# Attention scores from two 12-bit parts in halves of the array, and row maxima of two heads per VectorE instruction in layer 1

## The chip, the cores and the metric

One NeuronCore of a Trainium2 chip runs the whole program in one launch. The metric is the device time of that launch in microseconds (us): the median of the runs of one kernel. Where a stage is looked at, times are taken from one profiled execution.

## What is computed

The reference runs two pre-norm transformer layers over 16 sequences of 512 positions and 128 features, in float32:

```python
x = x + attn0(layernorm(x))    # 16 heads of 8 dims, causal mask, softmax, projection
x = x + moe(layernorm(x))      # 8 experts, the best 2 per row, exact gelu
x = x + attn1(layernorm(x))    # 16 heads of 8 dims, no mask, no projection
x = x + ffn_fp4(layernorm(x))  # silu(gate) * up, inputs and weights rounded to blockwise FP4

scores = einsum('bhtd,bhsd->bhts', q, k) / sqrt(8)
probs  = softmax(scores)       # exp(scores - row maximum) / row sum
attn   = einsum('bhts,bhsd->bhtd', probs, v)
```

A head has only 8 dimensions, so a score is a product over 8 terms, and its rounding must be near that of float32, since the FP4 rounding and the choice of experts behind it turn small differences into large ones.

## The kernel before

The program has four stages: attention of layer 0 (`attention`), routing, the experts, and `layer_one`, which runs the attention and the FP4 feed-forward of layer 1 together. A batch is one sequence. Its 16 heads are handled in G = 4 groups of HG = 4, and its 512 positions in TT = 4 tiles of 128. One group and one tile make a quad; a batch has 16.

*Stacks.* TensorE multiplies bf16 in one pass, so GpSimd splits q and k into three bf16 parts each (`split`: cast, subtract, cast, subtract; lines 449 to 456 in layer 0, 1739 to 1745 in layer 1). SyncE (SP) writes the parts to a scratch in memory and reads them back as stacks (`stack`): 3 x 3 x 8 = 72 rows per head, so that one matmul over these rows sums all nine products of parts. Per group that is six copies, three for q and three for k.

*Two passes over the scores.* The first (`scores_for_max`, L518 and L1862) computes scores with queries on the partitions and 96 rows of the stacks; VectorE takes each row's maximum (`take_max`, L702 with the causal mask added, L2094 without). GpSimd splits the maxima into three parts (`split_max`), TensorE turns them, ScalarE copies them out, and SP writes them into three more rows of the q stack (`max_out`), which meet rows of -1 in the k stack. The second pass (`scores_for_exp`, L531 and L1872) computes scores minus maximum, keys on the partitions, over all 128 rows; in layer 0 a second matmul (L534) adds the mask in the diagonal tile. ScalarE takes the exponential (L621, L2003), and `probs_v` (L547, L1884) multiplies with v, the four heads of a quad side by side in four column strips of the array, into `pv_bank`. It is issued in the middle of the following quad and waits for all four exponentials. The first pass runs ahead of the second, by one batch in layer 0 and by AHEAD = 9 quads in layer 1.

*Order.* Every engine runs its own program in order. In layer 0, per quad, TensorE issues for heads 0 to 3 the score for the exponential, its mask, then the score for the maximum, with `probs_v` of the quad before after head 1; at the end of the quad comes one use of the shared bank `misc` (`use_misc`: the transposes of x, of the maxima, of the output and of the attention rows, the projections of q, k, v and the output). Three banks rotate for maxima, three for exponentials. In layer 1 a slot has the same order; work in the MIDDLE table (transposes) follows `probs_v`, work in the END table (projections, gate, up, down) follows head 3. Maxima, `out` and `up` share a ring of S_BANKS = 3 banks that VectorE reads, all else a ring of T_BANKS = 4 that ScalarE reads (class `Uses`). A matmul waits until the bank's last use has been read.

## Time and profile before

| | before |
|---|---|
| median of 3 runs | 2488.23 us |
| lowest, highest run | 2487.95, 2495.49 us |
| the profiled execution, its span | 2507.41 us, 2505.6 us |
| PE, DVE, ACT, POOL busy | 83%, 66%, 55%, 41% |
| granted TensorE clock, mean | 0.921 |

PE is TensorE's matmuls, PEld its weight loads, DVE VectorE, ACT ScalarE, POOL GpSimd, SPq the queue of DMA issues on SP. "L1872" is line 1872 of the kernel before. Matmuls are pipelined and the profile models their ends: the distance between the starts of two matmuls says how long the first held the array, the duration in the row does not. A granted clock of 1.00 is 2.4 GHz, 0.50 is 1.2 GHz.

### The profile page before, as it was taken

To read this page: it belongs to the slowest core of one execution; us is meant where nothing else is said; L and a number is where in the kernel's file an instruction comes from. 1 tells how busy PE (TensorE), PEld (TensorE's weight loads), DVE (VectorE), ACT (ScalarE), POOL (GpSimd) and SP (SyncE) were. 2 spreads that over 40 slices of the span, in tenths; PEclk is the share of its full clock that TensorE was granted. 3 is DMA by queue.
4 is the path that set the end of the run, shared out by engine and by line. 5 is a ranking of instruction groups with operands and counts; after the bars stand their busy time and mean duration, and the time that the engine had idled before them with its cause. 6 is when DMAs were issued, how large, how long until landed. Compare 5 with 4: busy or idle time off the path is not lost. (4 is left out here: it accounts for less than half of the span.)

```text
span 2505.6 us, 44983 instructions
## 1 busy us (share of the span) xinstructions
PE 2080.6 (83%) x13629; PEld 1110.6 (44%) x13794; DVE 1658.2 (66%) x4906; ACT 1382.4 (55%) x3057; POOL 1025.8 (41%) x1681
## 2 busy tenths in 40 slices
PE   2899999999996444599974998889899898989984
PEld 1345545555553344599961333333333333333333
DVE  3778878888882634222113887888887787888864
ACT  0466656666664001244430776666767676767773
POOL 5333333323311676100016655556555556554322
PEclk9899989999998555799985999999999999999997
DMA  5222221222210111455532221122112122121100
GB/s 166 69 79 65 74 79 57 88 68 81 75 53 18 39 45 43 118 144 142 141 100 67 73 70 51 52 65 65 53 54 64 46 64 57 52 63 56 56 6 13
DMA packets 154206, 173.61 MB, mean 69 GB/s; under 512 B 38440, under 2 KB 122096, under 8 KB 153840
## 3 DMA queue, kind: packets, MB, share of 16 engines
q1 hardware_dynamic: 144320, 153.33, 20.6%
q0 software_dynamic: 8192, 16.79, 2.4%
q8 instruction: 114, 1.87, 0.3%
q14 instruction: 124, 1.02, 0.1%
q10 hardware_dynamic: 1456, 0.60, 0.1%
HBM read 119.78 MB, written 49.28 MB: 67 GB/s over the span
## 5 line engine op out<-in xcount | busy, mean ns | idle before, releaser
L2094 DVE TENSOR_REDUCE l_rowmax<-bank 128x1 f32<-128x512 f32 x1024 | 643.4, 682 | 139.3 <-PE bank L1862 127.3
L2003 ACT ACTIVATE l_probs<-bank 128x512 f32<-128x512 f32 x1024 | 549.9, 605 | 147.3 <-PE bank L1872 135.5
L702 DVE CUSTOM_DVE_ANT_0 bank<-bank,mask_rows_q 128x512 f32<-128x512 f32 (+3 forms) x1024 | 478.3, 518 | 152.2 <-PE bank L518 146.2
L621 ACT ACTIVATE l_probs<-bank 128x512 f32<-128x512 f32 (+3 forms) x1024 | 403.0, 440 | 239.3 <-PE bank L534 229.9
L1862 PE MATMUL bank<-k_stack,q_stack 96*128 96x512 bf16 x1024 | 397.6, 390 | 84.6 <-DVE l_rowmax L2094 51.9
L1872 PE MATMUL bank<-q_stack,k_stack 128*128 128x512 bf16 x923 | 352.0, 385 | 9.2 <-ACT l_hqT L2037 7.0
L518 PE MATMUL bank<-k_stack,q_stack 96*128 96x512 bf16 (+3 forms) x1024 | 312.5, 313 | 45.4 <-DMA k_stack<-scratch 36.6
L1884 PE MATMUL bank<-l_probs,v_aug 128*32 128x512 f32 x2048 | 275.4, 610 | 32.5 <-ACT l_probs L2003 27.1
L531 PE MATMUL bank<-q_stack,k_stack 128*128 128x384 bf16 (+3 forms) x960 | 280.8, 301 | 1.1 <-ACT l_probs L621 1.0
L534 PE MATMUL bank<-mask_rows_k,ident_bf 128*128 128x128 bf16 x1024 | 218.3, 220 | 12.0 <-DVE l_rowmax L702 6.8
L1872 PEld LDWEIGHTS bank<-q_stack,k_stack 128*128 128x128 bf16 x1024 | 99.6, 98 | 262.9 <-ACT l_probs L2003 156.8
L1862 PEld LDWEIGHTS bank<-k_stack,q_stack 96*128 96x128 bf16 x1024 | 100.3, 98 | 250.4 <-DVE l_rowmax L2094 149.2
L1483 ACT ACTIVATE experts_hT<-bank,experts_b 128x256 f32<-128x256 f32 x288 | 118.3, 470 | 155.9 <-PE bank L1455 155.9
L547 PE MATMUL bank<-l_probs,v_aug 128*32 128x512 f32 (+3 forms) x2048 | 191.6, 446 | 7.8 <-ACT l_oT L661 7.3
L469 POOL CAST l_rowmax_parts<-l_rowmax 128x16 bf16<-128x16 f32 x64 | 12.7, 198 | 442.0 <-DVE l_rowmax L702 442.0
L1502 DVE COPY experts_y<-bank 128x256 f32<-128x256 f32 x72 | 30.6, 425 | 212.9 <-PE bank L1468 212.9
L531 PEld LDWEIGHTS bank<-q_stack,k_stack 128*128 128x128 bf16 x1024 | 100.5, 98 | 157.0 <-ACT l_probs L621 126.9
L518 PEld LDWEIGHTS bank<-k_stack,q_stack 96*128 96x128 bf16 x1024 | 100.8, 99 | 122.0 <-DMA k_stack<-scratch 43.0
L1053 POOL DMA_INDIRECT rows_in<-route_xn,route_slot x128 | 125.3, 979 | 60.9 <-issue 36.9
L702 DVE DVE_READ_ACCUMULATOR2_ANT l_rowmax<- 128x1 f32 x1024 | 144.8, 141 | 0.0
L1686 POOL DMA_INDIRECT l_chosen_rows<-rows_out,l_slot_now x128 | 125.8, 983 | 41.4 <-issue 35.3
L1468 PEld LDWEIGHTS bank<-w,experts_hT 128*128 128x128 f32 x1152 | 139.8, 192 | 3.7
(271 smaller groups left out, 3243.8 us busy)
## 6 DMA issues: line engine op xcount, KB each, us to landing
q_stack<-scratch SPq DMA_DIRECT2D x384, 96.0 KB
k_stack<-scratch SPq DMA_DIRECT2D x384, 96.0 KB
experts_w<-in_w SPq DMA_DIRECT2D x72, 256.0 KB, 2.5
scratch<-l_q_parts SPq DMA_DIRECT2D x32, 384.0 KB, 2.7
scratch<-l_k_parts SPq DMA_DIRECT2D x32, 384.0 KB, 3.3
experts_rows<-rows_in SPq DMA_DIRECT2D x72, 128.0 KB, 2.2
rows_out<-experts_y SPq DMA_DIRECT2D x72, 128.0 KB, 2.1
q_stack<-l_rowmaxT SPq DMA_DIRECT2D x384, 4.0 KB, 2.3
```

The source lines that it names most:

```text
L518: nc.tensor.matmul(bank[:, 0:keys(t)], q_stack[n % 2][0:MAXROW, h, t * P:(t + 1) * P], k_stack[n % 2][0:MAXROW, h, 0:keys(t)], start=True, ...
L531: last = nc.tensor.matmul(bank[:, first(t):S], k_stack[n % 2][:, h, t * P:(t + 1) * P], q_stack[n % 2][:, h, first(t):S], start=True, stop ...
L534: last = nc.tensor.matmul(bank[:, first(t):first(t) + P], ident_bf[:, :], m["mask_rows_k"][:, :], start=False, stop=True)
L547: last = nc.tensor.matmul(pv_bank[j * VW:(j + 1) * VW, first(t):S], v_aug[n % 2][:, t, g * HG + j, :], probs[:, (quad * HG + j) % PSLOTS, ...
L621: nc.scalar.activation(probs[:, u % PSLOTS, c0:S], st_bank[bank_of(u)[0]][:, c0:S], ACT.Exp, scale=SCALE).then_inc(exp_done, 1)
L702: nc.vector.tensor_tensor_reduce(scores, scores, m["mask_rows_q"][:, S - keys(t):S], 1.0, LOWEST, ALU.add, ALU.max, rowmax[:, g % 2, c:c + ...
L1468: last = nc.tensor.matmul(y_bank[n % 2][:, s * E:(s + 1) * E], hT[n % 2][:, c, s * P:(s + 1) * P], m["w2"][:, e, c, :], start=c == 0, stop ...
L1862: nc.tensor.matmul(bank[:, :], q_stack[b % 2][0:MAXROW, h_, t * P:(t + 1) * P], k_stack[b % 2][0:MAXROW, h_, :], start=True, stop=True).th ...
L1872: nc.tensor.matmul(bank[:, :], k_stack[b % 2][:, h_, t * P:(t + 1) * P], q_stack[b % 2][:, h_, :], start=True, stop=True).then_inc(t_mm, 1)
L1884: last = nc.tensor.matmul(pv_bank[j * VW:(j + 1) * VW, :], v_aug[b % 2][:, t, g * HG + j, :], probs[:, (a * HG + j) % PSLOTS, :], start=t ...
L2003: nc.scalar.activation(probs[:, (a * HG + j) % PSLOTS, :], bank[:, :], ACT.Exp, scale=SCALE).then_inc(t_read, 1)
L2094: nc.vector.tensor_reduce(rowmax[:, g % 2, c:c + 1], bank[:, :], X_AXIS, ALU.max).then_inc(s_read, 1)
```

## The change

q, k and the maxima are split into two parts instead of three, as float32r values: the high part is the value rounded by a copy to that type, the low part the rest. A head's stack then has 2 x 2 x 8 = 32 rows, one row for a zero (so that the first pass uses 33 rows) and two rows for the maximum (35 in the second pass), and two heads stand above each other in the 128 partitions: heads 0 and 2 of a group from partition 0, heads 1 and 3 from partition 64 (`stacked_rows`). The stacks are four-byte, with half the number of heads per partition. A group takes eight stack copies of 64 KB and four copies of maxima instead of six of 96 KB and three. GpSimd's splits have two steps instead of four. The maxima are turned as float32.

TensorE issues scores by pairs of heads: both for the exponential, in layer 0 four mask matmuls of 64 columns for the two (from 64 rows each), then both for the maximum. In layer 0 `misc` work moves from the end of a quad to the middle of the next one, behind `probs_v`; ScalarE and VectorE read it before their third head there. In layer 1 the maxima, `out` and `up` use two pairs of adjacent banks, and one reduction takes the maxima of two heads; the ring that ScalarE reads has three banks instead of four; gate and up are issued as two gates, two ups, twice.

```diff
-PARTS = 3
-STACK = PARTS * PARTS * D
-MAXROW = 96
+PARTS = 2
+HALF = P // 2
+SLAB = PARTS * D
+ZEROROW = PARTS * SLAB
+MAXROW = ZEROROW + 1
+STACK_DMAS = 8
+MAX_DMAS = 2 * PARTS
 SCALE = float(D) ** -0.5
-MINUS_ONES = -(1.0 + 0xBF80 * 2.0 ** -23)
 MASKED = -1e30
 LOWEST = -3.4028234663852886e38
...
+def stacked_rows(stack, j, g, end):
+
+    low = HALF * (j % 2)
+    return stack[low:low + end, 2 * g + j // 2, :].bitcast(F32R)
+
+
+def stack_parts(sp, stacks, scratch, g, stacked):
+
+    for which, stack in enumerate(stacks):
+        for half in range(2):
+            heads = (g * HG + 2 * half) * S
+            for i in range(PARTS):
+                low = HALF * half + i * SLAB
+                first, step = (i, 0) if which == 0 else (0, P * S)
+                src = bass.AP(scratch.tensor, (which * PARTS + first) * P * S + heads, [[step, PARTS], [H * S, D], [1, 2 * S]])
+                sp.dma_start(stack[low:low + SLAB, 2 * g:2 * g + 2, :].rearrange("p h t -> p (h t)"), src).then_inc(stacked, 16)
+
+
+def stack_max(sp, stack, rowmaxT, g, max_rows):
+
+    for half in range(2):
+        for i in range(PARTS):
+            row = HALF * half + MAXROW + i
+            src = (2 * i + half) * 2 * TT
+            sp.dma_start(stack[row:row + 1, 2 * g:2 * g + 2, :].rearrange("p h (t q) -> p (h t) q", q=P),
+                         rowmaxT[src:src + 2 * TT, :]).then_inc(max_rows, 16)
+
+
...
+            fill(nc.vector, m["k_stack"][0], -1.0)
+            fill(nc.vector, m["q_stack"][0], 0.0)
+            nc.vector.memset(m["rowmax_parts"][:, :], 0.0).then_inc(filled, 1)
...
                     pool.wait_ge(parts_out, value(32 * b))
-                held(pool, b)
-                nc.gpsimd.tensor_scalar(parts[:, 0, :], f[:, :], 1.0, 0.0, ALU.mult, ALU.add).then_inc(split_step, 1)
-                pool.wait_ge(split_step, value(base + 1))
-                nc.gpsimd.tensor_tensor(f[:, :], f[:, :], parts[:, 0, :], ALU.subtract).then_inc(split_step, 1)
-                pool.wait_ge(split_step, value(base + 2))
-                held(pool, b)
-                nc.gpsimd.tensor_scalar(parts[:, 1, :], f[:, :], 1.0, 0.0, ALU.mult, ALU.add).then_inc(split_step, 1)
-                pool.wait_ge(split_step, value(base + 3))
-                nc.gpsimd.tensor_tensor(parts[:, 2, :], f[:, :], parts[:, 1, :], ALU.subtract).then_inc(split_step, 1)
+                nc.gpsimd.tensor_copy(parts[:, 0, :].bitcast(F32R), f[:, :]).then_inc(split_step, 1)
+                pool.wait_ge(split_step, value(4 * b + 2 * which + 1))
+                nc.gpsimd.tensor_tensor(parts[:, 1, :], f[:, :], parts[:, 0, :], ALU.subtract).then_inc(split_step, 1)
...
-                                            start=False, stop=True)
-                last.then_inc(st_mm, 1)
+                q, k = (stacked_rows(stacks[n % 2], j, g, ZEROROW + 1) for stacks in (q_stack, k_stack))
+                nc.tensor.matmul(bank[:, 0:keys(t)], q[:, t * P:(t + 1) * P], k[:, 0:keys(t)], start=True, stop=True).then_inc(s_mm, 1)
+
+            def scores_for_exp(b, n, g, t, pair):
+
+                banks = []
+                for j in pair:
+                    bank, taken = bank_of((g * TT + t) * HG + j)
+                    banks.append(st_bank[bank])
+                    if t == 0 and j == 0:
+                        pe.wait_ge(max_rows, value(16 * MAX_DMAS * (b * G + g + 1)))
+                    if n > 0 or taken > 0:
+                        pe.wait_ge(exp_done, value(UNITS * b + taken))
+                    q, k = (stacked_rows(stacks[n % 2], j, g, MAXROW + PARTS) for stacks in (q_stack, k_stack))
+                    nc.tensor.matmul(banks[-1][:, first(t):S], k[:, t * P:(t + 1) * P], q[:, first(t):S], start=True, stop=False)
+                for queries in range(2):
+                    for j, bank in zip(pair, banks):
+                        rows = slice(HALF * (j % 2), HALF * (j % 2 + 1))
+                        c0 = first(t) + HALF * queries
+                        last = nc.tensor.matmul(bank[:, c0:c0 + HALF], m["mask_rows_k"][rows, 1 + queries - j % 2, :], ident_bf[rows, rows],
+                                                start=False, stop=queries == 1)
+                        if queries == 1:
+                            last.then_inc(st_mm, 1)
 
...
-                    for j in range(HG):
-                        if j == HG // 2:
+                    for pair in ((0, 1), (2, 3)):
+                        if pair[0]:
                             if quad and r["e"]:
                                 probs_v(i, n, quad - 1)
                             if not quad and r["f"]:
                                 probs_v(i - 1, n - 1, QUADS - 1)
+                            if quad and (use := misc_use(quad - 1, i, r)):
+                                if before := previous_use(quad - 1, i, n):
+                                    read, count = misc_read(before)
+                                    pe.wait_ge(read, value(count))
+                                use_misc(use, misc_use(quad - 1, n, r)[1])
                         if r["e"]:
-                            scores_for_exp(i, n, g, t, j)
+                            scores_for_exp(i, n, g, t, pair)
                         if r["s"]:
-                            scores_for_max(i + 1, n + 1, g, t, j)
-                    use = misc_use(quad, i, r)
-                    if use:
-                        if before := previous_use(quad, i, n):
-                            read, count = misc_read(before)
-                            pe.wait_ge(read, value(count))
-                        use_misc(use, misc_use(quad, n, r)[1])
+                            for j in pair:
+                                scores_for_max(i + 1, n + 1, g, t, j)
 
             bodies(pe, body)
 
...
                         exp(i, n, quad, 0)
+                        exp(i, n, quad, 1)
                     if quad:
                         if use := misc_use(quad - 1, i, r):
                             read_misc(use, misc_use(quad - 1, n, r)[1])
                     if r["e"]:
-                        for j in range(1, HG):
-                            exp(i, n, quad, j)
+                        exp(i, n, quad, 2)
+                        exp(i, n, quad, 3)
                     if quad % TT == 0 and quad and r["e"]:
                         take_out(i, n, quad // TT - 1)
...
-                    if r["s"]:
-                        for j in range(HG):
+                    for j in range(HG):
+                        if quad and j == HG // 2 and (use := misc_use(quad - 1, i, r)):
+                            read_misc(use, misc_use(quad - 1, n, r)[1])
+                        if r["s"]:
                             take_max(i + 1, n + 1, quad, j)
-                    if use := misc_use(quad, i, r):
-                        read_misc(use, misc_use(quad, n, r)[1])
...
-S_BANKS = 3
-T_BANKS = 4
+S_PAIRS = 2
+T_BANKS = 3
 AHEAD = 9
...
-    END = [("v", 0, 0), ("qk", 0, -9), ("qk", 1, -8)]
-    for t in range(TT):
-        END += [("gate", t, F + 33)] + ([("up", t - 1, F + 33)] if t else [])
-    END += [("up", TT - 1, F + 33), ("down", 0, F + 45), ("down", 1, F + 53)]
+    END = [("v", 0, 0), ("qk", 0, -9), ("qk", 1, -8)] + [("gate", t, F + 33) for t in range(2)] + [("up", 0, F + 33)] + [
+        ("gate", t, F + 33) for t in range(2, TT)] + [("up", 1, F + 33), ("down", 0, F + 45), ("down", 1, F + 53)]
...
+                    pe.wait_ge(stacked[g], 16 * STACK_DMAS * (b + 1))
+                key, half = ("max", a, j // 2), j % 2
+                pair = s_pairs[at[key] % S_PAIRS] if half else s_pair(key)
                 t = TT - 1 - t
-                nc.tensor.matmul(bank[:, :], q_stack[b % 2][0:MAXROW, h_, t * P:(t + 1) * P],
-                                 k_stack[b % 2][0:MAXROW, h_, :], start=True, stop=True).then_inc(s_mm, 1)
+                q, k = (stacked_rows(stacks[b % 2], j, g, ZEROROW + 1) for stacks in (q_stack, k_stack))
+                last = nc.tensor.matmul(pair[:, half * S:(half + 1) * S], q[:, t * P:(t + 1) * P], k, start=True, stop=True)
+                if half:
+                    last.then_inc(s_mm, 1)
...
-                    if e is not None:
-                        scores_for_exp(e, j)
-                    if a is not None:
-                        scores_for_max(a, j)
+                    for j in pair:
+                        if e is not None:
+                            scores_for_exp(e, j)
+                    for j in pair:
+                        if a is not None:
+                            scores_for_max(a, j)
...
+            def take_max(a, half):
                 b, quad = divmod(a, QUADS)
                 g, t = divmod(quad, TT)
-                bank = written(("max", a, j))
-                if t == 0 and j == 0 and b * G + g >= 2:
-                    dve.wait_ge(rowmax_step, 4 * (b * G + g - 1))
-                c = j * TT + TT - 1 - t
...
+                if t == 0 and half == 0 and b * G + g >= 2:
+                    dve.wait_ge(rowmax_step, 2 * (b * G + g - 1))
+                largest = rowmax[:, g % 2, :].rearrange("p (i n) -> p i n", i=2)[:, :, half * TT + TT - 1 - t]
+                nc.vector.tensor_reduce(largest, pair[:, :].rearrange("p (i k) -> p i k", i=2), X_AXIS, ALU.max).then_inc(s_read, 1)
```

(`layer_one` gets the same split, stack and maximum copies; counts in waits and the layout of the weights' columns follow.)

## Rows read from the trace of the kernel before

**Rows 1.** The page: span, and busy time of each engine with its share.
```profile
span 2505.6 us, 44983 instructions
PE 2080.6 (83%) x13629; PEld 1110.6 (44%) x13794; DVE 1658.2 (66%) x4906; ACT 1382.4 (55%) x3057; POOL 1025.8 (41%) x1681
```
**Rows 2.** Two stretches, layers 0 and 1: length, busy PE PEld DVE ACT POOL, PEclk, DMA.
```profile
20.00:780.00 760.00, 686.81 (x5760) 362.43 (x5824) 569.99 (x2392) 460.07 (x1205) 235.80 (x528) 0.98 0.23 72
1340.00:2500.00 1160.00, 1015.46 (x5452) 406.61 (x5553) 903.42 (x1704) 775.83 (x1498) 594.49 (x908) 0.97 0.19 55
```
**Rows 3.** Timeline, layer 1, L1884 alone: start, length, engine, line, output<-inputs, count, [idle before].
```profile
2041.23 1.07 PE L1884 MATMUL bank<-l_probs,v_aug 128*32 128x512 f32 x8
...
2044.93 1.06 PE L1884 MATMUL bank<-l_probs,v_aug 128*32 128x512 f32 x8
...
2048.63 1.06 PE L1884 MATMUL bank<-l_probs,v_aug 128*32 128x512 f32 x8
...
2053.04 1.06 PE L1884 MATMUL bank<-l_probs,v_aug 128*32 128x512 f32 x8 [0.41 <-ACT l_probs L2003]
...
2060.62 1.07 PE L1884 MATMUL bank<-l_probs,v_aug 128*32 128x512 f32 x8
...
2072.39 1.06 PE L1884 MATMUL bank<-l_probs,v_aug 128*32 128x512 f32 x8
```
**Rows 4.** Timeline of layer 1, inside the slot that begins at 2041.23.
```profile
2042.23 0.39 PE L1872 MATMUL bank<-q_stack,k_stack 128*128 128x512 bf16 x1
2042.45 0.38 PE L1862 MATMUL bank<-k_stack,q_stack 96*128 96x512 bf16 x1
2042.65 1.09 ACT L2003 ACTIVATE l_probs<-bank 128x512 f32<-128x512 f32 x2 [0.83 <-PE bank L1872]
...
2043.11 1.02 PE L1898 MATMUL bank<-l_xnT,wqk 128*128 128x512 f32 x2
2043.97 0.38 PE L1872 MATMUL bank<-q_stack,k_stack 128*128 128x512 bf16 x1
```
**Rows 5.** Chain of work in order of time, layer 1, 2056 to 2080: start, length, what.
```profile
2061.45 2.39 DVE l_rowmax L2094 x4
...
2068.22 1.51 DVE l_hq L865
```
**Rows 6.** Groups of layer 0, 200 to 700 us: line, shapes, count, busy, mean, idle before.
```profile
L702 DVE CUSTOM_DVE_ANT_0 bank<-bank,mask_rows_q 128x512 f32<-128x512 f32 x182 | 122.9, 715 | 48.0 <-PE bank L518 46.5
```
**Rows 7.** Timeline of layer 0, from one probs_v to the next.
```profile
500.49 1.06 PE L547 MATMUL bank<-l_probs,v_aug 128*32 128x512 f32 x8
...
501.49 0.34 PE L531 MATMUL bank<-q_stack,k_stack 128*128 128x384 bf16 x1
...
501.92 1.37 ACT L621 ACTIVATE l_probs<-bank 128x384 f32<-128x384 f32 x3 [1.00 <-PE bank L534]
...
503.19 0.85 PE L547 MATMUL bank<-l_probs,v_aug 128*32 128x384 f32 x8
```
**Rows 8.** Waits of layer 0, 200 to 700 us: us in total, times, longest.
```profile
PE bank L518 <- DMA k_stack<-scratch: 11.3, 10, 2.5
```
**Rows 9.** Groups of layer 1, 1450 to 2450 us, two reductions of VectorE.
```profile
L2094 DVE TENSOR_REDUCE l_rowmax<-bank 128x1 f32<-128x512 f32 x902 | 567.8, 682 | 120.5 <-PE bank L1862 109.9 <-issue 10.0
...
L848 DVE TENSOR_REDUCE l_h_scales<-l_h 128x22 f32<-128x352 f32 x56 | 29.1, 520 | 1.9
```
**Rows 10.** Timeline of layer 0: transposes with four-byte weights, and narrow bf16 scores.
```profile
504.54 0.60 PE L576 MATMUL bank<-ident,l_oT 128*128 128x128 f32 x4
...
505.09 0.22 PE L518 MATMUL bank<-k_stack,q_stack 96*128 96x128 bf16 x1
...
505.15 0.22 PE L531 MATMUL bank<-q_stack,k_stack 128*128 128x128 bf16 x1
```
**Rows 11.** Timeline of the start: the first two of GpSimd's four steps of a split.
```profile
30.63 0.63 POOL L449 TENSOR_SCALAR l_q_parts<-l_q_f 128x512 bf16<-128x512 f32 x1 [4.80 <-ACT l_q_f L637]
31.34 1.15 POOL L451 TENSOR_TENSOR l_q_f<-l_q_f,l_q_parts 128x512 f32<-128x512 f32 x1
```

252 lines of the change are left out of this document (94 added, 158 removed).

## The prediction, made before the changed kernel was run

> **What bounds the kernel now.** The page comes first: TensorE is busy for 83% of the span, VectorE 66%, ScalarE 55% [rows 1]. These are means over stages, so the two attention stages are read alone, in the table of stretches: 760 us of layer 0 and 1160 us of layer 1, at a granted clock of 0.98 and 0.97, that is nearly always 2.4 GHz [rows 2]. The routing and the experts between them are not touched. TensorE shows 90% and 88% there, but modelled ends are in that, so starts have to be read.
>
> In layer 1 the loop is sixteen slots per batch, and the start of probs_v, once per slot, is its clock. Slots last 3.70, 3.70, 4.41 and 7.58 us, and the three after them 11.77 together [rows 3]; a batch comes to about 70. The timeline shows what fills a plain slot [rows 4]: probs_v holds TensorE for 1.00 us until the next score, eight scores follow 0.22 us apart, and then comes, where there is one, the work at the slot's end (the projection of q, 0.86). 1.00 + 8 x 0.22 + 0.86 + 0.10 to the next probs_v = 3.72: this slot is TensorE's, with nothing idle. The other row that matters is the first exponential: it begins 0.42 us after its score, two of them take 1.09, and probs_v waits for the last. That is a second chain through the same slot: 1.00 + 0.42 + 1.09 + 0.14 = 2.65 us.
>
> From the gate and up products on, the chain of work runs through VectorE for most of a third of the batch: four maxima in a row, 2.39 us, then 1.51 of the quantiser, and so on [rows 5]. There TensorE's time is worth little. In layer 0, 182 maxima of the widest kind in 500 us [rows 6] are 45.5 groups of four quads, so a group takes 11.0 us. From one probs_v to the next it goes 501.49 (scores) to 503.19 (probs_v) without a gap on TensorE that an exponential would explain [rows 7]; once per batch TensorE waits for k_stack, 1.1 us on average [rows 8].
>
> **The change part by part.** *Scores.* A score becomes one four-byte (float32r) matmul of 33 or 35 rows, and heads j and j+1 lie in the two halves of the array. No row shows such an instruction. From below, its 512 columns take what the bf16 score takes, 0.22 us [rows 4], and two heads take that together, so that eight scores cost 0.88 instead of 1.76. From above, its nearest four-byte row is the projection: 512 columns in 0.86 us as two records, 0.43 each [rows 4], and no overlap of heads: 3.44 us per slot. I take 0.22 and the overlap, because the projection needs several passes for full precision and the halves share neither rows nor banks. The Trainium skill, "FP8 and Floating Point Precision", section Matmul Precision, says that true FP32 makes four passes and that the reduced form reads four bytes and truncates them. The projection's 0.86 is four times 0.215, which agrees; by the page alone a score is 0.215, my lower end.
>
> *What that is worth in layer 1.* In the two slots that end with a projection the new path is 1.00 + 0.44 + 0.86 + 0.44 + 0.10, plus two added changes between halves and whole array, bounded by 0 and the 0.14 that the change into and out of probs_v costs (1.00 against 0.86 of streaming); I take 0.12 each: 3.08, above the other chain's 2.65. It saves 0.6 twice. One of the two slots with a down product (the other lies in VectorE's third) gives 0.6 as well, a plain slot only 2.85 - 2.65 = 0.2, since the exponentials then end last. In four slots the transposes stand between probs_v and the next scores; they are on both chains, and gain nothing but a change of mode: +0.12 each. Sum per batch: -1.2 - 0.6 - 0.2 + 0.5 = -1.5 us.
>
> *Maxima in pairs.* One maximum of 512 lasts 682 ns, one of 352 520 ns [rows 9], so 1.01 ns per element; in a row they come every 0.60 us (four in 2.39 [rows 5]). A pair of 1024 should come every 0.60 + 0.52 = 1.12 us instead of 1.20: 0.08 saved, at most 0.16 if the whole fixed part of 0.68 - 0.52 vanished, at worst nothing. Some 18 of the 32 pairs of a batch lie where VectorE ends last: -1.4 us. The up products taken in pairs start after the second gate: about +0.1. TensorE now waits for a pair until both of its heads are read; behind that wait stand the next probs_v and, through it, ScalarE, but the four banks of two pairs hold one maximum more than the three of today. The ring for exponentials loses one bank of four; the fourth score of a slot then waits for an exponential that ends at 1.96 us of 2.65, still in time. Layer 1: (-1.5 - 1.4 + 0.1) x 16 = -45 us.
>
> *Layer 0.* The scores shrink likewise, but a new order comes with it. The mask is added by four small matmuls per pair instead of one per head; and the shared bank's work (v, q, k, out, proj, the transposes) moves from the end of a quad to the middle of the next, right behind probs_v. There nothing covers it: the third and fourth scores come after it, their exponentials after them, and the next probs_v after those. Worked out for a group as that chain: probs_v 3.1 (0.86 of streaming for the full width, 2.1 for all four, and four times the 0.25 of gaps); four times 0.43 from score to exponential [rows 7], 0.05 for the later mask and 0.14 to probs_v, 2.5; two exponentials per quad, 0.54 and 0.46 for the wide ones [rows 4, 7] and by that line 1.6 for four widths, 3.2. That is 8.8. The moved work adds 1.9 (0.60 for the transposes [rows 10], a quarter of two 0.86 projections, v and proj of about 0.9 each, 0.5 each for two further sets of transposes, and 0.17 for the maxima), its changes of mode 0.3, and ScalarE reading four of the sixteen results ahead of the exponentials another 0.4 or so: 11.4 to 11.5 against 11.0 now. The wait for k_stack goes, since the split on GpSimd that feeds it drops from four steps to two, and is in the 11.0 only. I take +0.45 x 64 groups = +29 us. The bounds: if the moved work hides half, -0.5 per group, -32; if every step is exposed and the masks' eight weight loads also queue, +1.3, +83.
>
> *Queues.* Per group SP issues eight stack copies instead of six and four maximum rows instead of three. All run ahead of need except group 0 of a batch, whose copies start about 3 us sooner; without that cover the added issues would cost a microsecond per batch, 32 us in all. GpSimd's split loses a cast and a subtraction for each of q and k, 0.63 + 1.15 = 1.8 at most [rows 11]; that is exposed only while each layer fills: -3 us twice. The wider fills of the constants lie behind SP's issues and cost nothing.
>
> **Sum.** -45 + 29 - 6 = -22 us of the profiled 2505.6 span (2507.4 with what lies around it). That execution is 0.8% above the median of the runs, 2488.2; against the median it gives 2466.
>
> **The rivals.** *The moved work decides (slower).* If layer 0's middle of the quad costs +0.9 per group, which is the chain above with the 6% by which the measured group exceeds its own sum today (eight scores of each of four widths, 8 x 0.22 x 2.5 = 4.4, sixteen masks at 0.06, then 3.1 and 1.9: 10.4 against 11.0), that is +58, and if layer 1's slots save only the projections, 1.2 x 16 = 19, the kernel ends at 2488 + 58 - 19 - 6 = 2521. It decides from 0.8 per group on, where 64 groups eat 51 us. For it: in three quads of four today's work at the quad's end lies beside exponentials. Against: TensorE has half the scores left to do.
>
> *The halves don't overlap, or a pass takes 0.43 with overlap.* Then the pair costs 0.43 as before. Layer 1 keeps its TensorE path and pays the changes of mode, less VectorE's 1.3: about +14. In layer 0 both exponentials of a half quad come 0.25 later on average, 1.0 per group, on top of 0.45: 1.45 x 64 = +93. 2488 + 14 + 93 - 6 = 2589. The rows that speak for it: four transposes with four-byte weights take 0.60, 0.15 each, while narrow bf16 scores come every 0.06 [rows 10]; if two weight loads follow each other, a narrow pair takes 0.30 whatever its columns. The Trainium skill, "TensorE: Matmul & The Clock Gate", section Weight-path perf modes, keeps its fast weight load from FP32 and gives columns / 1.2 otherwise; estimated from it 107 ns each, 0.21 per pair, a narrow pair would sit between the two cases.
>
> *Much faster.* If the group of layer 0 is TensorE's even after the move, it falls by about a microsecond (half the scores' 4.3, less 0.9 for masks and modes, until VectorE's share ends last): -60; layer 1 gives -3.5 x 16 = -56: 2488 - 60 - 56 - 6 = 2366.
>
> *Neither overlap nor a short pass.* 8 x 0.21 more in each of 256 slots of layer 1 alone: +430, near 2920.
>
> **How the numbers follow.** The forecast's case 0.42 (2430 to 2500), much faster 0.19, the moved work decides 0.17, no overlap 0.16, neither 0.06. A measurement of this kernel tells 0.3%, 7.5 us, from no change. Faster by more: 0.32 + 0.19 = 0.51; within: 0.08 + 0.02 = 0.10; slower: the rest, 0.39. The range reaches from the fast case's upper part to the one without overlap, 2385 to 2600, and leaves out "neither" and half of "much faster", 0.16. Cases of both signs hold weight, so the likeliest one's own range, 2430 to 2500, stands beside it.
>
> **What would show it.** In layer 1, scores of two heads starting within 0.05 us of each other; the slots of the projections at 3.1 us; a pair of maxima every 1.12 us. In layer 0, work of the shared bank right behind probs_v with ScalarE idle in front of the third exponential, and the group at 11.4. Starts 0.22 or 0.43 apart within a pair would make the forecast wrong, as would a fallen granted clock.

## The result, and the profile after

| | before | after |
|---|---|---|
| median of the runs | 2491.13 us (10 runs) | 2973.93 us (10 runs) |
| ratio, 95% interval | | 1.1875 [1.1823, 1.1926] |
| the profiled execution | 2507.41 us | 2997.66 us |
| granted TensorE clock, mean | 0.921 | 0.720 |
| layer 0, first to last start of probs_v | 689.7 us | 1058.4 us |
| layer 1, the same | 1063.3 us | 1176.5 us |

The forecast was 2466 us, with a range to 2600. The kernel became 19% slower. Layer 0 lost 369 us and layer 1 lost 113: 482 of the 490 us between the two profiled executions (the one of the changed kernel is among its longer runs, which took 2931 to 3010 us). The page of the changed kernel (span, busy time by engine, then 40 slices of the span, a digit each):

```profile
span 2995.9 us, 46587 instructions
...
PE 2612.6 (87%) x14818; PEld 1429.7 (48%) x14818; DVE 1631.2 (54%) x4330; ACT 1394.7 (47%) x3057; POOL 862.0 (29%) x1296
...
PE   3899999999999996444999399999999999999995
...
PEclk9757557557655855556999657777877877877786
```

Against [rows 1], VectorE, ScalarE and GpSimd have smaller shares, and TensorE a larger one. The row PEclk tells why: 5 to 8 in most of the attention stages, where [rows 2] had 0.98 and 0.97. The table of stretches, as in [rows 2]: one of each layer, and two short ones of layer 0 (start, length, busy PE PEld DVE ACT POOL, PEclk, DMA):

```profile
100.00:800.00 700.00, 678.70 (x4532) 362.85 (x4532) 378.78 (x1569) 309.88 (x800) 100.76 (x217) 0.63 0.16 49
...
404.00:420.00 16.00, 16.00 (x93) 8.67 (x94) 7.52 (x32) 6.43 (x17) 1.10 (x3) 0.50 0.29 93
440.00:472.00 32.00, 30.01 (x289) 15.81 (x286) 21.69 (x95) 19.66 (x53) 5.04 (x10) 1.00 0.09 33
...
1700.00:2500.00 800.00, 735.21 (x3451) 315.34 (x3450) 549.79 (x707) 483.43 (x931) 360.02 (x495) 0.76 0.19 56
```

In 404 to 420 TensorE is busy for 16.00 of 16.00 us, and its clock stays at 0.50, that is 1.2 GHz. In the kernel before, a busy TensorE fell to 1.2 GHz behind a pause too, but rose again at once (same view of before, ahead of it a stretch of layer 1 for the experiments):

```profile
1400.00:2400.00 1000.00, 909.20 (x4933) 359.66 (x5027) 811.67 (x1535) 704.80 (x1362) 529.37 (x813) 0.99 0.20 57
...
312.00:316.00 4.00, 1.45 (x17) 0.75 (x18) 1.49 (x11) 1.33 (x5) 1.95 (x7) 0.94 0.49 133
316.00:320.00 4.00, 4.00 (x19) 1.69 (x18) 2.27 (x6) 1.58 (x3) 3.19 (x7) 0.50 0.25 86
320.00:324.00 4.00, 4.00 (x26) 2.42 (x25) 2.69 (x10) 1.67 (x4) 0.00 (x0) 0.71 0.45 131
324.00:328.00 4.00, 4.00 (x45) 2.44 (x43) 3.14 (x15) 2.78 (x9) 0.00 (x0) 1.00 0.37 107
```

In before it is at 2.4 GHz from 324 on, with TensorE as busy as in 404 to 420 of after. So busy time in the profile alone doesn't bring the clock back here. Now the timeline of after: four transposes at 1.2 and at 2.4 GHz, then in layer 1 a plain slot at 1.2 GHz, and one with a projection at 2.4 GHz:

```profile
413.35 1.12 PE L582 MATMUL bank<-ident,l_attn 128*128 128x128 f32 x4
...
454.91 0.65 PE L577 MATMUL bank<-ident,l_oT 128*128 128x128 f32 x4
...
2385.99 1.93 PE L1864 MATMUL bank<-l_probs,v_aug 128*32 128x512 f32 x8
...
2390.48 1.94 PE L1864 MATMUL bank<-l_probs,v_aug 128*32 128x512 f32 x8
...
2406.73 1.06 PE L1864 MATMUL bank<-l_probs,v_aug 128*32 128x512 f32 x8
...
2407.73 0.50 PE L1853 MATMUL bank<-q_stack,k_stack 35*128 35x512 f32 x2
...
2408.07 0.40 PE L1842 MATMUL pair<-k_stack,q_stack 33*128 33x512 f32 x2
...
2408.39 1.12 PE L1878 MATMUL bank<-l_xnT,wqk 128*128 128x512 f32 x2
...
2409.45 0.50 PE L1853 MATMUL bank<-q_stack,k_stack 35*128 35x512 f32 x2
...
2409.79 0.40 PE L1842 MATMUL pair<-k_stack,q_stack 33*128 33x512 f32 x2
...
2410.12 1.06 PE L1864 MATMUL bank<-l_probs,v_aug 128*32 128x512 f32 x8
```

The halves overlap as the change says: two scores of 512 columns are one row of 0.40 us together. But such a pair takes longer than the 0.22 of one bf16 score [rows 4]: from the pair for the exponential to the pair for the maximum it is 0.34 (2407.73 to 2408.07), and 0.32 more to the projection, which takes 1.06 instead of 0.86. So the slot lasts 3.39 us (2406.73 to 2410.12) instead of 3.70 [rows 3], where 3.08 was forecast. The plain slot, 2.85 us before, takes 4.49 at 1.2 GHz (2385.99 to 2390.48).

### The profile page after: what moved, and what is told of

The parts are those of the page before. It is cut to its first block and busy times, and to the rows that moved or that the text cites. A ratio compares the mean times of both kernels' runs of the same rounds, so it can differ in the third digit from the quotient of the medians.

```text
span 2995.9 us, 46587 instructions
## 1 busy us (share of the span) xinstructions
PE 2612.6 (87%) x14818; PEld 1429.7 (48%) x14818; DVE 1631.2 (54%) x4330; ACT 1394.7 (47%) x3057; POOL 862.0 (29%) x1296
## 5 line engine op out<-in xcount | busy, mean ns | idle before, releaser
L2078 DVE TENSOR_REDUCE l_rowmax<-pair 128x2 f32<-128x1024 f32 x512 | 618.4, 1221 | 256.4 <-PE pair L1842 234.3
L704 DVE CUSTOM_DVE_ANT_0 pair<-pair,mask_rows_q 128x512 f32<-128x512 f32 (+3 forms) x1024 | 477.3, 519 | 331.9 <-PE pair L518 331.7
L518 PE MATMUL pair<-k_stack,q_stack 33*128 33x512 f32 (+3 forms) x1024 | 381.1, 542 | 32.0 <-DMA k_stack<-scratch 20.6
L1853 PE MATMUL bank<-q_stack,k_stack 35*128 35x512 f32 x1024 | 387.0, 580 | 20.3 <-ACT l_probs L1987 16.3
L622 ACT ACTIVATE l_probs<-bank 128x384 f32<-128x384 f32 (+3 forms) x672 | 276.4, 437 | 224.5 <-PE pair L536 117.6
L1842 PE MATMUL pair<-k_stack,q_stack 33*128 33x512 f32 x1024 | 315.2, 512 | 58.6 <-DVE l_rowmax L2078 36.0
L1853 PEld LDWEIGHTS bank<-q_stack,k_stack 35*128 35x128 f32 x1024 | 154.6, 220 | 389.2 <-ACT l_probs L1987 199.1
L531 PE MATMUL bank<-q_stack,k_stack 35*128 35x384 f32 (+3 forms) x672 | 301.7, 530 | 9.4 <-ACT l_probs L622 9.4
L550 PE MATMUL bank<-l_probs,v_aug 128*32 128x512 f32 (+3 forms) x2048 | 288.9, 651 | 4.1 <-ACT l_oT L662 2.2
L518 PEld LDWEIGHTS pair<-k_stack,q_stack 33*128 33x128 f32 x1024 | 202.9, 266 | 59.8 <-DVE l_rowmax L704 24.6
L531 PEld LDWEIGHTS bank<-q_stack,k_stack 35*128 35x128 f32 x672 | 153.7, 258 | 148.6 <-issue 80.8
L531 PE MATMUL pair<-q_stack,k_stack 35*128 35x512 f32 (+3 forms) x352 | 185.0, 526 | 13.7 <-ACT l_probs L622 10.4
L1842 PEld LDWEIGHTS pair<-k_stack,q_stack 33*128 33x128 f32 x1024 | 140.9, 236 | 80.2 <-DVE l_rowmax L2078 47.2
```

The lines of the kernel that those rows point to most:

```text
L518: nc.tensor.matmul(bank[:, 0:keys(t)], q[:, t * P:(t + 1) * P], k[:, 0:keys(t)], start=True, stop=True).then_inc(s_mm, 1)
L531: nc.tensor.matmul(banks[-1][:, first(t):S], k[:, t * P:(t + 1) * P], q[:, first(t):S], start=True, stop=False)
L550: last = nc.tensor.matmul(pv_bank[j * VW:(j + 1) * VW, first(t):S], v_aug[n % 2][:, t, g * HG + j, :], probs[:, (quad * HG + j) % PSLOTS, ...
L622: nc.scalar.activation(probs[:, u % PSLOTS, c0:S], st_bank[bank_of(u)[0]][:, c0:S], ACT.Exp, scale=SCALE).then_inc(exp_done, 1)
L704: nc.vector.tensor_tensor_reduce(scores, scores, m["mask_rows_q"][:, S - keys(t):S], 1.0, LOWEST, ALU.add, ALU.max, rowmax[:, g % 2, c:c + ...
L1842: last = nc.tensor.matmul(pair[:, half * S:(half + 1) * S], q[:, t * P:(t + 1) * P], k, start=True, stop=True)
```

## Experiments

Three theories stood after this. **A:** matmuls over part of the array's rows don't hold the clock, however busy TensorE is. **B:** the four-byte type does it. **C:** TensorE now has too little to do. The runs are in groups by what they tell apart, with ratios against the kernel before, run on the same chip. Its median was 2485 to 2500 us on these chips, so a difference of some 15 us between runs of different groups tells nothing. Fences show the main lines of an edit, and `...` stands for lines left out.

### Rows or type

*Whole rows.* The changed kernel, with each score and mask over all 128 rows (a score is then a sum of two heads, and heads don't overlap).

```diff
 def stacked_rows(stack, j, g, end):
...
-    low = HALF * (j % 2)
-    return stack[low:low + end, 2 * g + j // 2, :].bitcast(F32R)
+    return stack[:, 2 * g + j // 2, :].bitcast(F32R)
...
```

> The changed kernel with every score and mask matmul over all 128 rows instead of one half (it computes the sum of two heads' scores, so its output is not the reference's; order, counts and types are those of the changed kernel, but two heads can no longer run side by side). Theory A (halves of the array do not hold TensorE's clock, however busy it is): granted clock at 0.95 or more in both attention stages, 2480 to 2600 us. Theory B (four-byte single-pass matmuls do not hold it): clock near 0.5 to 0.8 as in the changed kernel, over 3000 us. Theory C (TensorE simply has too little to do now): as A, since the scores take twice the time again; the next runs separate A from C.

Measured: 2656.83 us, 1.0643 [1.0563, 1.0724]. Stretches of both layers:

```profile
100.00:800.00 700.00, 679.47 (x5802) 414.52 (x5801) 484.19 (x2015) 395.50 (x1025) 129.61 (x279) 1.00 0.20 62
1700.00:2500.00 800.00, 751.19 (x3931) 410.29 (x3928) 613.37 (x805) 551.26 (x1058) 369.99 (x511) 0.99 0.19 57
```

The four-byte type holds the clock (1.00, 0.99): theory B falls. The kernel without overlap is 317 us faster than the one with it. Its time lies above the 2480 to 2600 us that theory A gave it.

*Halves in bf16.* The changed kernel with parts, maxima and stacks in bf16 (without the third parts, so that scores have 16 bits).

```diff
-    return stack[low:low + end, 2 * g + j // 2, :].bitcast(F32R)
+    return stack[low:low + end, 2 * g + j // 2, :]
...
-        qk_parts = [sb("q_parts", [P, PARTS, S]), sb("k_parts", [P, PARTS, S])]
+        qk_parts = [sb("q_parts", [P, PARTS, S], BF16), sb("k_parts", [P, PARTS, S], BF16)]
...
```

> The changed kernel with bf16 instead of float32r for parts, stacks and maxima, still two parts and still in halves of the array (it leaves out the third parts, so scores have 16 bits). Theory A (halves): granted clock as low as in the changed kernel, 2850 to 3000 us. Theory B (four-byte type): clock back to 0.97, 2420 to 2500 us. Theory C (too little to do): as A.

Measured: 2686.41 us, 1.0762 [1.0683, 1.0841].

```profile
100.00:800.00 700.00, 621.62 (x5570) 259.97 (x5570) 461.16 (x1940) 376.61 (x981) 123.04 (x273) 0.77 0.11 31
1700.00:2500.00 800.00, 709.08 (x4032) 242.07 (x4031) 628.32 (x812) 566.06 (x1093) 379.06 (x526) 0.88 0.12 35
```

The clock is low with bf16 too, 0.77 and 0.88 against 0.63 and 0.76 with four bytes, which again speaks against B. The loss is smaller than the 2850 to 3000 us of theory A, and why the clock is higher than with four-byte parts stays open. The run also tells what a pair costs. A slot with a projection, at 2.4 GHz:

```profile
1594.14 1.06 PE L1864 MATMUL bank<-l_probs,v_aug 128*32 128x512 f32 x8
1595.13 0.39 PE L1853 MATMUL bank<-q_stack,k_stack 35*128 35x512 bf16 x2
1595.36 0.38 PE L1842 MATMUL pair<-k_stack,q_stack 33*128 33x512 bf16 x2
1595.67 1.12 PE L1878 MATMUL bank<-l_xnT,wqk 128*128 128x512 f32 x2
1596.73 0.39 PE L1853 MATMUL bank<-q_stack,k_stack 35*128 35x512 bf16 x2
...
1597.27 1.06 PE L1864 MATMUL bank<-l_probs,v_aug 128*32 128x512 f32 x8
```

It lasts 3.13 us, near the forecast's 3.08: the first pair behind probs_v or the projection starts 0.23 ahead of the next in bf16 (1595.13 to 1595.36) and 0.34 in four bytes, while the step from a pair to the projection (0.31 against 0.32) and the projection (1.06) cost the same in both. It isn't the halves either: in the run with whole rows the first two four-byte scores behind probs_v start 0.34 apart, the following ones 0.23.

### Rows in the kernel before

*Both passes over 64 rows.* Nothing of the change; in layer 1 the scores use partitions 64 to 127 alone, one at a time, and leave out most products of parts.

```diff
-                nc.tensor.matmul(bank[:, :], q_stack[b % 2][0:MAXROW, h_, t * P:(t + 1) * P],
+                nc.tensor.matmul(bank[:, :], q_stack[b % 2][P // 2:P, h_, t * P:(t + 1) * P],
...
-                nc.tensor.matmul(bank[:, :], k_stack[b % 2][:, h_, t * P:(t + 1) * P],
+                nc.tensor.matmul(bank[:, :], k_stack[b % 2][P // 2:P, h_, t * P:(t + 1) * P],
...
```

> The kernel before, with the scores of layer 1 over partitions 64 to 127 only (64 rows of bf16, one half, never two at once; it leaves out most products of parts). Each score still takes 0.22 us, so TensorE has as much to do as before. Theory A (halves): the granted clock of layer 1 falls from 0.97 to 0.75 to 0.9 and the kernel takes 2550 to 2750 us. Theories B and C: clock 0.97, 2490 us within 20.

Measured: 2691.19 us, 1.0781 [1.0699, 1.0863]. Layer 0 stays (681.6 us), layer 1 goes from 1063 to 1242.

```profile
1400.00:2400.00 1000.00, 939.23 (x4245) 333.06 (x4238) 695.32 (x1305) 606.28 (x1149) 477.29 (x728) 0.83 0.18 50
```

The same columns, the same type, and TensorE busier than before (939 against 909 us): the scores use 64 rows, one half of the array, and the clock falls from 0.99 to 0.83, as theory A has it.

*Half of the columns.* The kernel before, with 256 of the 512 columns in layer 1's exponential pass, so that TensorE pauses more (the exponential reads these twice, and the other half of the queries is left out).

```diff
-                nc.tensor.matmul(bank[:, :], k_stack[b % 2][:, h_, t * P:(t + 1) * P],
-                                 q_stack[b % 2][:, h_, :], start=True, stop=True).then_inc(t_mm, 1)
+                nc.tensor.matmul(bank[:, 0:S // 2], k_stack[b % 2][:, h_, t * P:(t + 1) * P],
+                                 q_stack[b % 2][:, h_, 0:S // 2], start=True, stop=True).then_inc(t_mm, 1)
...
```

> The kernel before with the exponential's scores of layer 1 over 256 of the 512 columns (the exponential reads these twice; the other half of the keys is left out): TensorE works over whole rows but has 0.44 us less to do per slot, so that it pauses in the plain slots, as the halves make it pause in the changed kernel. Theory C (too little to do lowers the clock): layer 1's clock falls below 0.9 and the kernel takes 2550 us or more. Theory A (it is the halves): clock 0.95 or more, 2430 to 2490 us.

Measured: 2481.51 us, 0.9965 [0.9941, 0.9989].

```profile
1400.00:2400.00 1000.00, 878.43 (x5083) 364.22 (x5083) 821.13 (x1555) 718.11 (x1385) 530.99 (x821) 0.96 0.20 56
```

TensorE is less busy than in before (878 against 909 us), and the clock is at 0.96, not below 0.9: theory C falls as the main cause. The run shows one thing more: 1024 scores at half of 0.22 are 113 us less for TensorE in layer 1, and the time gains 10. That is what TensorE's score time was worth there, on the kernel before.

*Every second score over 64 rows,* and *both passes over 72 rows of the whole array* (the rows of the maxima left out), again in layer 1 of the kernel before:

```diff
-                nc.tensor.matmul(bank[:, :], q_stack[b % 2][0:MAXROW, h_, t * P:(t + 1) * P],
+                nc.tensor.matmul(bank[:, :], q_stack[b % 2][0:P // 2, h_, t * P:(t + 1) * P],
...
```

> The kernel before, and in its second layer only the max pass of the scores is taken over partitions 0 to 63 (the products of partitions 64 to 71 are left out, so the maxima are not the reference's); the exp pass and the first layer stay over the whole array. One score matmul in two is over half of the rows, never two at once. Theory A (matmuls over half of the rows don't hold the granted clock): the window 1400 to 2400 us shows a clock between the 0.84 of all scores over 64 rows and the 0.99 of none, and the time lies between 2540 and 2640 us, about half of the 200 us that all scores over 64 rows cost. Theory B (the type) or C (too little work for TensorE): the clock stays at 0.99 and the time at 2490 within 15 us.

```diff
...
-                nc.tensor.matmul(bank[:, :], k_stack[b % 2][:, h_, t * P:(t + 1) * P],
+                nc.tensor.matmul(bank[:, :], k_stack[b % 2][0:STACK, h_, t * P:(t + 1) * P],
...
```

> The kernel before, and in its second layer both passes of the scores are taken over partitions 0 to 71 of the whole array (the rows of the maxima are left out, so the result is not the reference's). 72 rows are hardly more than the 64 of the run in which the clock of this layer fell to 0.84 and the layer took 179 us longer, but the array isn't used in halves. Theory A1 (few rows in use lower the clock): the window 1400 to 2600 us shows 0.84 to 0.92 and the time is 2600 to 2680 us. Theory A2 (the use of the array in halves does it, by its clock and by its changes of mode): the clock stays at 0.98 or more and the time at 2491 within 12 us.

Measured: 2597.19 us, 1.0388 [1.035, 1.0427], for every second score; 2536.88 us, 1.0158 [1.0106, 1.021], for 72 rows. The stretch of the run with every second score over 64 rows:

```profile
1400.00:2400.00 1000.00, 952.75 (x4545) 337.58 (x4631) 766.95 (x1429) 679.22 (x1255) 509.76 (x779) 1.00 0.19 54
```

and its timeline:

```profile
2050.10 0.39 PE L1862 MATMUL bank<-k_stack,q_stack 64*128 64x512 bf16 x1
2050.42 0.39 PE L1872 MATMUL bank<-q_stack,k_stack 128*128 128x512 bf16 x1
2050.74 0.39 PE L1862 MATMUL bank<-k_stack,q_stack 64*128 64x512 bf16 x1
```

The stretch with 72 rows:

```profile
1400.00:2400.00 1000.00, 927.98 (x4843) 358.75 (x4842) 785.62 (x1492) 680.67 (x1309) 519.13 (x802) 0.94 0.20 56
```

For the later runs theory A was split: A1, few rows in use lower the clock, and A2, the use of the array in halves does it by itself. The first time lies in A's band and still refutes its expectation: the clock is 1.00. What it paid is the change between half and whole array: scores start 0.32 apart instead of 0.22 [rows 4], so 0.10 us per change. With 72 rows there is no such change, and the clock falls a little (0.94), by less than A1 said and more than A2. So in layer 1 of this kernel the clock is 0.99 with 96 and 128 rows, 1.00 with 64 and 128 in turn, 0.94 with 72, and 0.83 with 64 in both passes. The step from 72 to 64 is also the step into one half, and these runs don't tell the two apart; the next ones do.

### Giving the rows back

*An extra matmul over the whole array.* The changed kernel, with one more bf16 matmul of ones, 128 rows and 512 columns, ahead of each pair of exponential scores.

```diff
...
+                    if j == pair[0]:
+                        whole_array(nc, m, banks[-1])
...
```

> The changed kernel with one extra bf16 matmul of ones over the whole array, 512 columns, ahead of each pair of scores for the exponential, into the bank that the pair then overwrites: 0.22 us more of TensorE time per pair at 2.4 GHz, two pairs per quad, 512 quads, 220 us of added work. Theories A and C: the clock rises to 0.95 or more and the kernel gets faster in spite of the added work, 2500 to 2700 us. Theory B, or a clock that nothing but the change's own matmuls sets: clock as before, 3050 us or more.

Measured: 2804.72 us, 1.1236 [1.1115, 1.1357].

```profile
100.00:800.00 700.00, 665.69 (x5920) 347.41 (x6024) 472.41 (x1946) 384.35 (x987) 126.63 (x273) 0.99 0.19 62
1700.00:2500.00 800.00, 740.66 (x3839) 319.11 (x3908) 561.90 (x742) 511.12 (x965) 355.54 (x490) 0.88 0.17 52
```

1024 added matmuls that compute nothing, 225 us at 0.22 each, make the changed kernel 169 us faster, since layer 0's clock, 0.63 in the same stretch of the changed kernel, is 0.99 here. All of the gain is layer 0's (1058 to 872 us); layer 1, at 0.88, takes 1180, as without them. So the expectation of A and C is met in layer 0's clock only: the time is 105 us above its 2700.

*The exponential pass over 64 rows of its half,* the added rows zeros for q (k's stack holds -1 there); then *both passes,* 62 and 64 rows:

```diff
-                q, k = (stacked_rows(stacks[b % 2], j, g, MAXROW + PARTS) for stacks in (q_stack, k_stack))
+                q, k = (stacked_rows(stacks[b % 2], j, g, HALF) for stacks in (q_stack, k_stack))
...
```

> The changed kernel, and in both layers a score of the exp pass takes all 64 rows of its half instead of 35: the 29 added rows hold zeros for q, so the result is the same. Two heads then use 128 rows at a time. Theory A1 (few rows in use lower the clock): the clock of the first layer rises from about 0.63 to above 0.75, and the time falls below 2900 us. Theory A2 (the use in halves does it, however many rows): the clock stays as it was in the changed kernel, and the time at 2974 within 30 us.

```diff
-MAXROW = ZEROROW + 1
+MAXROW = HALF - PARTS
...
-                q, k = (stacked_rows(stacks[b % 2], j, g, ZEROROW + 1) for stacks in (q_stack, k_stack))
+                q, k = (stacked_rows(stacks[b % 2], j, g, MAXROW) for stacks in (q_stack, k_stack))
```

> The changed kernel, and in both layers the scores of the max pass take 62 rows of their half and those of the exp pass all 64 (the rows of the maxima move to 62 and 63, the rows between hold zeros for q); the result is the same. With the exp pass alone at 64 rows, time fell from 2974 to 2721 us. Theory A1 (few rows in use lower the clock): the clock of both layers is at 0.95 or more, and the time is what the forecast would have been with its clock: 2450 to 2540 us. Rival A2 (halves lower it in part, whatever their rows): the clock stays at the 0.86 and 0.92 that the run before had in its two layers, and the time at 2650 to 2721.

Measured: 2720.72 us, 1.0898 [1.0841, 1.0955], and 2657.21 us, 1.073 [1.0663, 1.0796]. The exponential pass alone:

```profile
100.00:700.00 600.00, 562.13 (x4673) 303.15 (x4671) 388.80 (x1623) 316.61 (x825) 102.12 (x220) 0.88 0.19 59
1700.00:2500.00 800.00, 719.50 (x3960) 320.31 (x3959) 619.15 (x814) 561.57 (x1072) 388.12 (x533) 0.93 0.19 58
```

The same stretches with both passes filled:

```profile
100.00:700.00 600.00, 548.82 (x5002) 297.32 (x5001) 412.33 (x1734) 338.82 (x883) 111.91 (x239) 0.95 0.19 62
1700.00:2500.00 800.00, 725.41 (x4107) 316.50 (x4100) 637.85 (x835) 580.20 (x1111) 384.93 (x531) 0.96 0.19 60
```

and from its timeline the start of probs_v (L550) at the head of a group of layer 0, at 2.4 GHz, of the next group and of the one four groups on, with the first of the moved work (L564, a projection):

```profile
332.75 1.06 PE L550 MATMUL bank<-l_probs,v_aug 128*32 128x512 f32 x8 [0.22 <-ACT l_oT L662]
333.74 1.12 PE L564 MATMUL bank<-l_xnT,wqk 128*128 128x512 f32 x2
...
345.14 1.06 PE L550 MATMUL bank<-l_probs,v_aug 128*32 128x512 f32 x8
...
382.47 1.07 PE L550 MATMUL bank<-l_probs,v_aug 128*32 128x512 f32 x8 [0.22 <-ACT l_oT L662]
```

Only rows that add zero to the scores were added (and the maxima put behind them), and the time falls by 253 and in all by 317 us; no other part of the kernel changed. That is the strongest evidence for theory A1: the halves are used as in the changed kernel, and only the rows in use differ. But while the clock is back at 0.95 and 0.96, as A1 said, the time isn't at its 2450 to 2540 us; it lies in the 2650 to 2721 of the rival. Layer 1 now takes 1047 us, 16 less than before; layer 0 takes 843, 153 more than before. There a group lasts 12.39 us at 2.4 GHz (332.75 to 345.14), and 12.43 on the mean of four (to 382.47), not 11.4 to 11.5.

### The order of layer 0, and the pairs

*The moved work alone,* on the kernel before: `use_misc` and its readers moved to the middle of the next quad. *Put back,* on the changed kernel. *Put back and rows filled.* In short form:

```diff
+                        if quad and j == HG // 2 and (use := misc_use(quad - 1, i, r)):
+                            read_misc(use, misc_use(quad - 1, n, r)[1])
...
-                    if use := misc_use(quad, i, r):
-                        read_misc(use, misc_use(quad, n, r)[1])
```

> The kernel before with one part of the change alone: in layer 0 the work of the shared bank moves from the end of a quad to the middle of the next, behind probs_v, on TensorE, ScalarE and VectorE (scores stay bf16 over whole rows, in the old order). The prediction's chain: the moved work stands where nothing covers it, +0.45 us per group of layer 0, +29 us (2515 to 2550 if every step is exposed); clock unchanged at 0.98. Rival: it is covered all the same, within 8 us of the kernel before.

> The changed kernel, and in its first layer the work that it moved behind the next quad's first probs_v is put back to the end of its own quad on TensorE, ScalarE and VectorE; the halves, the two parts and the second layer stay. The same move by itself cost the kernel before 54 us. If that price holds beside the halves: 2974 - 54 = 2920 us at that clock, and up to twice the 54 us (2866) where the first layer runs at 1.2 GHz; the granted clock stays low. Rival: the first layer is bound by TensorE at 1.2 GHz, which is busy without a pause, so where the work stands doesn't matter: 2974 within 20 us.

> The run with all 64 rows of each half in use, and layer 0's moved work put back to the end of its own quad on TensorE, ScalarE and VectorE. The move alone cost the kernel before 54 us, and putting it back under a low clock gave nothing that the time shows. If TensorE is at 2.4 GHz here, this run is 40 to 60 us below the run that it is built on; if the clock is still low, within 30 us of it or above.

| | time, us | ratio to before | layer 0, us |
|---|---|---|---|
| before, work moved | 2545.83 | 1.0211 [1.0193, 1.0228] | 738.1 |
| changed, put back | 3050.27 | 1.2227 [1.2159, 1.2295] | 1121.2 |
| changed, rows filled | 2657.21 | 1.073 [1.0663, 1.0796] | 842.5 |
| changed, rows filled, put back | 2592.31 | 1.0364 [1.0309, 1.0419] | 800.1 |

The move costs 54 us in the kernel before, 0.84 per group, and 65 us (2657 to 2592) in the changed kernel at a high clock, a little more than the 40 to 60 of the expectation. These two runs don't have the same clock in layer 0 (0.95 and 0.93), so groups at 2.4 GHz say more. Four of the run with rows filled and work put back:

```profile
491.12 1.07 PE L550 MATMUL bank<-l_probs,v_aug 128*32 128x512 f32 x8
...
536.20 1.07 PE L550 MATMUL bank<-l_probs,v_aug 128*32 128x512 f32 x8
```

That is 11.27 per group, against 12.43 with the work moved. At the low clock putting it back costs 76 us instead, a miss of both expectations. A stretch of layer 0 in that run (changed, put back):

```profile
500.00:700.00 200.00, 198.92 (x1215) 99.59 (x1214) 105.74 (x426) 79.69 (x211) 24.93 (x57) 1.00 0.16 49
```

and four transposes of its timeline there:

```profile
503.42 1.11 PE L582 MATMUL bank<-ident,l_attn 128*128 128x128 f32 x4
```

The granted clock reads 1.00, but the four transposes take 1.11 us, which is what they take at 0.50 (1.12 above), not the 0.65 of 2.4 GHz. So layer 0 ran at 1.2 GHz from end to end here, and the 1.00 can't be the level: the row of the page shows no change until the end of that layer, and the view apparently reads a stretch with no change ahead of it as full. The same holds for the start of the run with the exponential pass alone filled: up to 147 us its probs_v takes 1.93, as at 1.2 GHz above, so its 0.88 is nearer 0.84 (an estimate: 553 us at 0.87 and 47 at 0.50). Why this order never got back to 2.4 GHz, while the moved order did now and then, wasn't settled.

*The pairs of maxima alone,* on the kernel before (pairs of banks, three banks for ScalarE, gates and ups two by two):

```diff
-                nc.vector.tensor_reduce(rowmax[:, g % 2, c:c + 1], bank[:, :], X_AXIS, ALU.max).then_inc(s_read, 1)
+                largest = rowmax[:, g % 2, :].rearrange("p (j t) -> p j t", j=HG)[:, 2 * half:2 * half + 2, TT - 1 - t]
+                nc.vector.tensor_reduce(largest, pair[:, :].rearrange("p (i k) -> p i k", i=2), X_AXIS, ALU.max).then_inc(s_read, 1)
```

> The kernel before with the other part alone: in layer 1 two pairs of banks, one reduction for the maxima of two heads, scores issued by pairs, up products in pairs, three banks for ScalarE's ring; bf16 scores over whole rows. The prediction: a pair every 1.12 us instead of 1.20, -1.3 us per batch, about 2470 us, clock unchanged. Rival: TensorE waits longer for a pair than for a bank, or the third ScalarE bank is missed: 2490 to 2530.

Measured: 2492.84 us, 1.001 [0.9987, 1.0033]. The group of the pair reductions:

```profile
L2100 DVE TENSOR_REDUCE l_rowmax<-pair 128x2 f32<-128x1024 f32 x512 | 610.8, 1220 | 185.3 <-PE pair L1861 168.6 <-issue 16.3
```

A pair lasts 1220 ns against 2 x 682 [rows 9], and in a row pairs start 1.13 us apart, as forecast, so VectorE is relieved by 33 us, but it waits 169 us for TensorE to finish pairs, where in before, over the whole run, it was 127 for single banks:

```profile
L2094 DVE TENSOR_REDUCE l_rowmax<-bank 128x1 f32<-128x512 f32 x1024 | 643.4, 682 | 139.3 <-PE bank L1862 127.3 <-issue 11.6
```

No gain; 2470 was expected.

## Why the prediction was wrong

- **The step that failed** is the first sentence on the stages: "at a granted clock of 0.98 and 0.97, that is nearly always 2.4 GHz". Every duration of the sum came from these rows, and the sum took for granted that the new matmuls would be granted the same clock; it was 0.63 and 0.76. No rival carried a fall; it is named only in the last line of what would make the forecast wrong. Filling the rows gives back 216 us in layer 0 and 129 in layer 1 (stage lengths, 1058 to 843 and 1176 to 1047). What is left at 0.95 is another 50 us in layer 0 (64 groups of 12.39 are 793, the stage took 843). By this estimate about 395 of the 490 us are the clock.
- **Scores:** the overlap was right, "I take 0.22" was the mis-sized term of a slot. The first four-byte pair behind probs_v or a projection takes 0.34, not 0.22 (0.23 in bf16). The slot of 3.39 is 0.31 above the forecast, and 0.22 to 0.24 of that are its two such pairs. **The changes of mode** were taken at 0.24 a slot for the two added ones; the slot in bf16 shows 0.29 (3.13 against 2.84), so they were nearly right, and probs_v, 1.00 to the next score as before, pays no more than it did. So a slot gained 0.31 instead of 0.62, and layer 1 at the restored clock gained 16 us instead of 45. In layer 0, with rows filled, four-byte pairs of 128, 256 and 384 columns for the maxima start 0.15, 0.20 and 0.26 ahead of the next pair (from 340.53, 337.95 and 335.15): some 0.10 above their columns, at 0.055 per 128 [rows 4]. The weight load of a four-byte score has a row of 0.19 us (the prediction estimated 0.107), that of a bf16 score one of 0.10, and a load that is in part not hidden would look like this; no run isolates it. The prediction weighed weight loads only in a rival.
- **The pairs of maxima**, -1.4 us per batch: nothing measurable (2492.84 against 2491.78). Their price, 1.12 apart, was right (1.13); what was missed is that VectorE then waits for both banks.
- **Layer 0**, "I take +0.45 x 64 groups = +29 us": at 2.4 GHz a group is 12.39, so 793 against 690 before, +103, beyond the upper bound of 83. By stage lengths the moved work costs 48 us on the kernel before (738 against 690); at 2.4 GHz beside filled halves it is 12.43 against 11.27, 1.16 per group, 74 us, above the rival's 0.9 and far from 0.45. The other 30 or so belong to the rest of the change in layer 0 (halves, four masks per pair, heads by pairs), which was not taken apart by a run: with the work put back a group is still 11.27, against 10.8 before (690 by 64). An estimate of why the halves bring layer 0 no gain: they save 2.2 of the 4.4 us that the prediction gives to a group's scores, and sixteen pairs at 0.10 above their columns take 1.6 of it back, before masks and changes of mode. The wait for k_stack, which was said to go, fell from 36.6 to 20.6 us in the whole run.
- **The rival "the moved work decides"** named a real loss of the right size, 54 against 58 us, a tenth of what happened. "The halves don't overlap" was wrong as a mechanism: they do, and the run in which they don't (whole rows) is 317 us faster. It is also as fast as the one with overlap and filled rows (2656.83 and 2657.21), so the overlap as built brings nothing in sum even with most of the clock back.

No version that does all of the work beats the kernel before. A layer 0 of before with a filled layer 1 would have about the 16 us of the latter, by the stage lengths; it wasn't built.

## What to carry to other kernels

When an edit changes how many rows of the array its matmuls use, the granted clock is a term of the sum and a rival of its own, since all durations of the profile hold for the clock at which they were taken. If two small matmuls are to share the array, let them use all the rows of their halves, with zeros where there is no data: that cost nothing in a slot at 2.4 GHz here (3.39 us with and without) and gave 317 us (2973.93 to 2657.21). And count every boundary between halves and whole array, 0.10 to 0.15 us each here, and 0.1 for a four-byte pair behind other work, before counting the columns saved.

## What was unexpected of the hardware

- TensorE at 1.2 GHz while busy for 16.00 of 16.00 us, and at 1.2 GHz through some 1100 us of layer 0 in one run. The Trainium skill, "TensorE: Matmul & The Clock Gate", section "What's actually happening", has the clock follow how busy the array has been. The rows agree only if that isn't the profile's busy time: with 33 and 35 rows per half the clock was 0.63 and 0.76 in the two layers, with 62 and 64 it was 0.95 and 0.96, at the same columns.
- An unneeded matmul can pay: 225 us of added TensorE work, 169 us less time.
- A change between half and whole array costs about 0.10 us (0.32 against 0.22 between starts). The Trainium skill, "TensorEngine Tiling (Array Packing)", section "Key Properties", says that changing the tiling mode drains the engine; the trace agrees that the change has a price, and doesn't show what the time is spent on.
- Behind probs_v the first four-byte score of 512 columns, or pair of them in halves, takes 0.34 us to the next, the later ones 0.23; a bf16 pair takes 0.23 at once.
- The granted clock of a view can read 1.00 where the engine ran at 1.2 GHz: a row whose price at both levels is known (four transposes, 0.65 and 1.12 us) tells it. The Trainium skill, "TensorE: Matmul & The Clock Gate", section "Seeing it yourself", warns that the records of the clock aren't always to be trusted; the run with the work put back agrees.
